# A fused decoder layer on one core: the order of its self-attention stages on POOL, VectorE, ScalarE and TensorE

## The diff under test

The lists of four engines are reordered, and one PSUM bank is exchanged for another:

- The row statistics of the first layer norm (`ln_a` on VectorE, `ln_in` on POOL) are made two tiles ahead and no longer one. `ln_b`, which applies them one tile ahead, opens VectorE's round.
- POOL's round is `norms`, `z_rstd`, `ln_in`, `y_rstd`, `weights`; before it was `ln_in`, `y_rstd`, `norms`, `z_rstd`, `weights`. `y_rstd` moves from the round after `tail_a` into the same round.
- VectorE's `v_bd` moves from before `normalise` to behind it, ahead of `softmax`.
- TensorE's `x_T` moves from behind the transposes `p_T` to ahead of `project`, and ScalarE's to ahead of `y_evac`. The transposed rows go to bank 7 from tile 2 on; the waits follow (`x_T` for the exponential two tiles back, `scores` for the rows' evacuation, `project` no longer).

```diff
--- before.py
+++ after.py
@@ -375,6 +375,9 @@
         def x_bank(t):
             return 0 if later(t, 2) else 1
 
+        def first_x_bank(t):
+            return 7 if later(t, 2) else 0
+
         def b_k(copy, eng, t, c):
 
             eng.wait_ge(b["k"], 2 * t + c + 1)
@@ -506,6 +509,7 @@
                                     pattern=[[-1, P]], channel_multiplier=1).then_inc(consts, 1)
             pool.wait_ge(consts, 11)
             ln_in(0, 0)
+            ln_in(1, 1)
             nc.gpsimd.memset(tri_b[:, :], 1.0).then_inc(consts, 1)
             nc.gpsimd.memset(ones_b[:, :], 1.0)
             nc.gpsimd.memset(blank[:, 0:D], 0)
@@ -561,10 +565,10 @@
                 if isinstance(i, int) and i == T - 1:
                     fetch(0, 0)
                     fetch(1, 1)
-                stage_of(ln_in, i, p, -1)
-                stage_of(y_rstd, i, p, 4)
                 stage_of(norms, i, p, 0)
                 stage_of(z_rstd, i, p, 4)
+                stage_of(ln_in, i, p, -2)
+                stage_of(y_rstd, i, p, 3)
                 stage_of(weights, i, p, 1)
             pipeline(pool, body, A_FIRST, T - 1)
 
@@ -659,7 +663,8 @@
                 if later(t, 2):
                     act.wait_ge(a["q"], 2 * (t - 1))
                     act.wait_ge(a["xlo"], t - 1)
-                nc.scalar.activation(xT[:, p, :], bank[0][:, 0:P], ACT.Copy, scale=g1_sb[:, 0:1]).then_inc(a["xT"], 1)
+                nc.scalar.activation(xT[:, p, :], bank[first_x_bank(t)][:, 0:P], ACT.Copy, scale=g1_sb[:, 0:1])\
+                  .then_inc(a["xT"], 1)
                 act.wait_ge(a["xT"], t + 1)
                 nc.scalar.activation(xT_hi[:, p, :], xT[:, p, :], ACT.Copy).then_inc(a["xhi"], 1)
 
@@ -732,10 +737,10 @@
                     x_T(0, 0)
                 stage_of(squares, i, p, 0)
                 stage_of(q_T, i, p, 1)
+                stage_of(x_T, i, p, -1)
                 stage_of(y_evac, i, p, 3)
                 stage_of(lambda t, q: p_T(t, q, 0), i, p, 2)
                 stage_of(lambda t, q: p_T(t, q, 1), i, p, 2)
-                stage_of(x_T, i, p, -1)
                 stage_of(lambda t, q: exp_half(t, q, 0), i, p, 1)
                 stage_of(lambda t, q: exp_half(t, q, 1), i, p, 1)
                 stage_of(lambda t, q: o_T(t, q, 0), i, p, 2)
@@ -1019,6 +1024,7 @@
 
             dve.wait_ge(x_first, 16)
             ln_a(0, 0)
+            ln_a(1, 1)
             ln_b(0, 0)
             for n in range(SELF_SPLITS):
                 split_slice(n)
@@ -1027,19 +1033,20 @@
             def body(i, p):
                 if isinstance(i, int) and i == 0:
                     x_lo(0, 0)
+                if isinstance(i, int) and i == 2:
+                    dve.wait_ge(x_rest, 16)
                 if isinstance(i, int) and i == 3:
-                    dve.wait_ge(x_rest, 16)
                     dve.wait_ge(w_out, 32)
-                stage_of(ln_a, i, p, -1)
+                stage_of(ln_b, i, p, -1)
                 stage_of(sums, i, p, 0)
+                stage_of(ln_a, i, p, -2)
                 stage_of(tail_b, i, p, 4)
-                stage_of(ln_b, i, p, -1)
                 if isinstance(i, int) and 2 <= 2 * i + 1 < ALL_SPLITS:
                     split_slice(2 * i + 1)
                 stage_of(tail_a, i, p, 3)
-                stage_of(v_bd, i, p, 1)
                 stage_of(x_lo, i, p, -1)
                 stage_of(normalise, i, p, 0)
+                stage_of(v_bd, i, p, 1)
                 stage_of(softmax, i, p, 1)
                 stage_of(tail_c, i, p, 4)
                 if isinstance(i, int) and i == 0:
@@ -1470,11 +1477,11 @@
 
             def x_T(t, p):
                 pe.wait_ge(a["xn"], t + 1)
-                if later(t, 4):
-                    pe.wait_ge(a["yS"], t - 3)
                 if later(t, 1):
                     pe.wait_ge(a["xT"], t)
-                nc.tensor.transpose(bank[0][:, 0:P], xn[:, p, :], ident[:, :]).then_inc(a["xT_ps"], 1)
+                if later(t, 3):
+                    pe.wait_ge(a["exp"], 2 * (t - 2))
+                nc.tensor.transpose(bank[first_x_bank(t)][:, 0:P], xn[:, p, :], ident[:, :]).then_inc(a["xT_ps"], 1)
 
             def qkv(t, p):
                 pe.wait_ge(a["xT"], t + 1)
@@ -1510,6 +1517,7 @@
                 pe.wait_ge(a["qT"], 2 * t + 2)
                 if later(t, 1):
                     pe.wait_ge(a["exp"], 2 * t)
+                pe.wait_ge(a["xT"], T if isinstance(t, int) and t + 3 >= T else t + 3)
                 for h in range(2):
                     M(bank[6 + h][:, :], ident_b[:, :], causal[:, :, :].rearrange("q h k -> q (h k)"), start=True, stop=False)
                 for k in range(NBLK):
@@ -1542,7 +1550,6 @@
 
             def project(t, p):
                 pe.wait_ge(a["oT"], 2 * (t + 1))
-                pe.wait_ge(a["xT"], T if isinstance(t, int) and t >= T - 3 else t + 4)
                 if later(t, 1):
                     pe.wait_ge(a["yS"], t)
                 for k in range(NBLK):
```

## The computation

```python
def _L0_attn_ref(x, g1, Wq, Wkv, Wout, g2):
    xn = layernorm(x, g1)
    q = xn @ Wq.T                       # 16 heads of 64
    kv = xn @ Wkv.T                     # one k and one v head for all
    k, v = (kv[..., :DIM_HEAD], kv[..., DIM_HEAD:])
    q, k = (l2norm(q * SCALE), l2norm(k))
    q, k = (q * srt, k * srt)
    sim = jnp.einsum('bhid,bjd->bhij', q, k)
    sim = jnp.where(causal_mask, max_neg, sim)
    attn = jax.nn.softmax(sim, axis=-1)
    out = jnp.einsum('bhij,bjd->bhid', attn, v)
    out = out.transpose(0, 2, 1, 3).reshape(b, n, HEADS * DIM_HEAD)
    return layernorm(out @ Wout.T, g2)
...
x = _layernorm(x + _L0_attn_ref(x, ...), axis=-1)
```

## Baseline

| | |
|---|---|
| time, median of 3 runs | 898.39 us (897.47 to 901.26) |
| the profiled execution: its time, its span | 900.36 us, 898.6 us |
| busy share of the span: PE, PEld, DVE, ACT, POOL | 92%, 75%, 76%, 67%, 50% |
| `norms` on POOL (L537) | 32 times, 3,092 ns mean, the first at 16.4 us, the last at 331.3 us |
| granted TensorE clock, 240 to 300 us | 1.00 of full speed |
| the chain that ended last, by engine | PE 53%, issue 20%, POOL 13%, DVE 9% |

### One profiled run, no edit

How to read it: one execution, slowest core, us unless ns; L and a number is a source line. 1 busy time by engine, 2 the same in 40 slices (tenths; PEclk the granted TensorE clock), 3 DMA queues, 4 the chain that set the end, 5 groups by cost and what they waited for, 6 DMA issues and landing times.

```text
span 898.6 us, 24475 instructions
## 1 busy us (share of the span) xinstructions
PE 823.7 (92%) x8284; PEld 674.9 (75%) x8284; DVE 679.3 (76%) x2100; ACT 599.5 (67%) x1380; POOL 451.6 (50%) x441
## 2 busy tenths in 40 slices
PE   4798889998999898899999999999999989999996
PEld 3577667776777676688788888888888768978862
DVE  4987788888888886788988888888889975643425
ACT  1576666766676665677677777776767667665645
POOL 5465666666666663222143434444352437774543
PEclk9999999999999999999999999999999999999999
DMA  7399999300000000000000000000000037767746
GB/s 253 67 142 142 139 144 141 44 0 0 0 0 0 0 1 3 5 6 7 5 21 15 18 18 18 18 15 20 12 24 12 19 105 217 230 206 225 211 137 236
DMA packets 69385, 64.66 MB, mean 72 GB/s; under 512 B 5703, under 2 KB 54986, under 8 KB 69169
## 3 DMA queue, kind: packets, MB, share of 16 engines
q1 hardware_dynamic: 62592, 51.42, 29.9%
q0 software_dynamic: 4624, 9.61, 3.0%
q10 hardware_dynamic: 2080, 2.49, 0.9%
HBM read 35.37 MB, written 28.58 MB: 71 GB/s over the span
## 4 chain that ended last, share of the span: by engine, by line
PE 53%; issue 20%; POOL 13%; DVE 9%; ACT 2%; DMA 2%; SPq 0%; POOLq 0%; ACTq 0%; DVEq 0%
PE bank L1466 7%; PE bank L1635 7%; PE bank L1763 6%; PE bank L1659 6%; PE bank L1468 6%; PE bank L1467 6%; POOL rq L537 6%; PE bank L1773 3%; PE bank L1647 3%; POOL PR L542 2%; PE bank L1753 2%; POOL rs L482 2%; POOL rs L547 2%; POOL rs L551 2%; PE bank L1775 1%
## 5 line engine op out<-in xcount | busy, mean ns | idle before, releaser
L398 ACT COPY VBD<-bank 64x512 f32<-64x512 f32 x192 | 111.4, 580 | 32.6 <-PE bank L1468 29.9
L542 POOL TENSOR_TENSOR PR<-PR,rL 128x1024 f32<-128x1024 f32 x32 | 61.2, 1912 | 113.0 <-DVE rL L988 113.0
L574 POOL TENSOR_TENSOR PR<-PR,rL 128x1024 f32<-128x1024 f32 x32 | 60.8, 1899 | 113.1 <-DVE rL L1084 113.1
L537 POOL TENSOR_TENSOR rq<-ssq,mhalf 128x17 f32<-128x17 f32 x32 | 98.9, 3092 | 5.2 <-DVE ssq L950 5.2
L635 POOL DMA_INDIRECT zbuf<-PT,KBD x71 | 69.7, 982 | 41.5 <-ACT PT L883 29.1
L625 POOL DMA_INDIRECT xbuf<-xg,slot x64 | 65.0, 1015 | 35.9 <-DVE xg L1271 23.1
L1397 DVE SCALAR_TENSOR_TENSOR stage<-bank,b_now,early 128x128 f32<-128x128 f32 x142 | 43.4, 346 | 51.5 <-ACT early L875 47.4
L1763 PE MATMUL bank<-xT,w_now 128*128 128x128 f32 x568 | 76.8, 279 | 1.6 <-DMA w_now<-in_wl 1.5
L1635 PE MATMUL bank<-KBD,QT 128*64 128x128 f32 x1024 | 69.9, 278 | 6.6 <-DVE PR L1075 6.6
L1763 PEld LDWEIGHTS bank<-xT,w_now 128*128 128x128 f32 x568 | 73.3, 200 | 2.2 <-issue 2.1
L1635 PEld LDWEIGHTS bank<-KBD,QT 128*64 128x64 f32 x1024 | 55.0, 136 | 22.4 <-issue 20.4
(11 more groups left out here) (254 smaller groups left out, 2392.4 us busy)
## 6 DMA issues: line engine op xcount, KB each, us to landing
w_now<-in_wl SPq DMA_DIRECT2D x71, 256.0 KB
xbuf<-blank SPq DMA_DIRECT2D x1, 17160.0 KB, 133.1
KBD<-xbuf SPq DMA_DIRECT2D x71, 65.0 KB
VBD<-zbuf SPq DMA_DIRECT2D x4, 512.0 KB, 4.9
out<-X SPq DMA_DIRECT2D x8, 256.0 KB, 2.3
cT<-in_ctxT ACTq DMA_DIRECT2D x16, 96.0 KB, 2.0
zbuf<-PT,KBD POOLq DMA_INDIRECT x71, 3.6
wl_sb<-in_wl POOLq DMA_DIRECT2D x1, 1024.0 KB, 9.4
```

The costliest lines, as they stand in the source:

```text
L398: u = copy(VBD[h * SEQ:(h + 1) * SEQ, p, s, lo:lo + blocks, :], bank[CHUNK_BANK[c]][s * SEQ:(s + 1) * SEQ, :].rearrange("k (a d) -> k a d" ...
L537: nc.gpsimd.tensor_tensor(rq[:, :], ssq[:, :], mhalf[:, 0:HEADS + 1], ALU.pow).then_inc(a["pow"], 1)
L542: nc.gpsimd.tensor_tensor(v, v, rL[:, p, :].unsqueeze(2).broadcast_to([P, HEADS, SEQ]), ALU.mult)\
L574: nc.gpsimd.tensor_tensor(v, v, rL[:, p, :].unsqueeze(2).broadcast_to([P, HEADS, SEQ]), ALU.mult)\
```

## Expected

A loop of POOL and VectorE bounds the self-attention round: 1.9 + 0.1 + 3.1 + 0.1 + 3.3 + 0.85, about 9.35 us for 10.0. 28 rounds x 0.65 is 18 us less: 880 us, range 871 to 892.

## On the chip

Run time went up by 1.0%.

| | before | changed |
|---|---|---|
| time, median of 10 runs each on one chip | 899.55 us (897.47 to 904.12) | 909.06 us (908.39 to 912.17) |
| ratio | | 1.0104, 95% interval 1.0084 to 1.0124 |
| the profiled execution: its time, its span | 900.36 us, 898.6 us | 913.25 us, 911.5 us |
| a self-attention round, 175 to 305 us | 9.97 us | 10.54 us |
| the last `norms` power starts at | 331.3 us | 341.8 us |

The change made the kernel 1.0% slower; the forecast was 880 us. Of the 12.9 us between the two spans, 10.5 lie ahead of the last of these powers, so in self-attention.

A forecast was written before the change was run, and what follows sets the result against it.

The forecast's parts named there:

- VectorE's floor of 9.0 us: VectorE's own work in a self-attention round: 10.0 us less the 1.0 us it waits for the second small power.
- The loop of the two engines: POOL's division and norms' power, then VectorE's scaling, copy and softmax sums, releasing the next division: about 9.35 us a round.
- POOL's two small powers: Two powers ahead of the norms' power on POOL; the change takes their 1.0 us out of the loop.
- PE's wait should go: The transpose's 0.91 us wait on PE should vanish, leaving PE's floor at its 9.06 us a round.
- The value-block copy inside the loop: VectorE's 0.84 us copy enters the loop behind the scaling, counted as 0.85 us in the new round.
- the named way to a slower kernel: Squares' sums late, norms no sooner, copy in loop: 0.84 us more a round, about 925 us; slower by over 0.5%: 0.06.

## Looking back

### Why the prediction was wrong

**The main cause.** The new order lets VectorE's `xn` (a 128x128 scaling, SBUF to SBUF) start just behind the start of POOL's softmax division, and it then stands still until the division ends: 1.6 to 2.0 us in place of 0.35. VectorE's list has no wait for another engine left, so these 1.4 us lengthen the round directly. With `xn` alone moved ahead of the softmax sums, clear of the division, and every other part of the change kept, `xn` took 0.35 us, the round fell from 10.54 to 9.39 us and the time was 0.9795 (0.9763 to 0.9826) times that of the kernel before. This move also ends PE's wait for `xn`. The collision without that wait is seen in two kernels on one chip with the transpose put back to its old place, in both of which PE waits 1.2 us a round for bank 7: with `xn` in the division's way the round was 10.54 us (ratio 1.0193), with `xn` behind the sums 9.97 us (1.0020). So this collision, with the wait on PE that came with it, turned a gain of 2% into a loss of 1%.

**The step that failed.** It is VectorE's floor of 9.0 us, the round before less the 1.0 us that VectorE waited. That is the old list with `xn` in its old place, where it ran beside the norms' power and took 0.35 us. The sum has no term for `xn` at its new place, beside the division, and did not ask what POOL does in that moment. With 1.4 us of standing still the list took 10.54 us: VectorE was busy 55.3 of 60 us, and apart from 0.2 or 0.3 us of issue here and there no wait was left in it. The loop of the two engines shows the same: the sums of squares stand behind `xn` on VectorE and the norms' power behind those on POOL, so the norms started 3.26 us behind the start of the division (247.65 - 244.39) where the sum had 1.9 + 0.1. The two other parts of the loop came out as forecast (3.10 us for 3.2, and 4.17 us for 3.3 + 0.85). POOL's two small powers did leave the loop, as forecast.

**PE's wait should go.** The forecast had the 0.9 us for which the transpose waits on PE vanish. It grew to 1.45 us a round, because the transpose was moved forward and `xn` came later. In the changed kernel it was a consequence and not what closed the round: with the transpose put back alone, the wait for `xn` went, one of 1.2 us for bank 7 took its place, and the round stayed at 10.54 us.

**The value-block copy inside the loop.** Priced at 0.85 us, and the named way to a slower kernel was this copy with norms that do not start sooner, at 925 us. The first half of that came true, the norms did start late, though not because the squares were late: the sums waited for `xn`. With the copy put back alone the round was 10.40 us and the ratio 1.0068, so in the changed kernel, where VectorE's list closed the round, its place cost only 0.14 us. Once `xn` was clear of the division the price was about right: from VectorE's answer to the next division 4.43 us passed (253.73 - 249.30), 0.35 of it `xn`, against 3.34 in the kernel before, which leaves about 0.74 us for the copy. No run had the copy put back there.

**The loop itself was sized nearly right.** Forecast 9.35 us a round and 18 us in all; with the collision removed the round measured 9.39 us and the kernel took 881.74 us against 900.88, 19.1 us less. That the two agree so closely is in part luck: that kernel has `xn`'s 0.35 us inside the loop, which the forecast did not, and the forecast's other terms together were 0.3 us too long. With only the two engines' new lists, `xn` behind the sums, the transpose in its old place and the rows in bank 0, it was 9.21 us a round and 0.9800 of the time.

**Two more holds lay behind the first.** With `xn` put merely behind the sums, it took 0.34 us, but PE waited 1.2 us for it, the round was 10.26 us and the ratio stayed at 1.0107. With the transpose also put back behind the softmax transposes, the scores waited 1.2 us for the evacuation of bank 7, the round was 9.97 us and the ratio 1.0020. Each looks, by itself, as if the collision were harmless. What told them apart was naming, in each trace, what PE waited for.

### What to carry to other kernels

When an instruction moves, its duration is not carried along as a constant: ask what GpSimd will be doing at the new place. Keep VectorE's scalings of whole tiles from SBUF to SBUF out of the time of a large GpSimd multiply, and put reductions there, which ran undisturbed. When an engine is given new work or a new order, add up its list anew from rows at the new places, not by taking a wait off the old round. A fix that removes a stall and does not move the time is not evidence against the cause; look which wait has taken its place before the theory is dropped.

### What the runs showed of the hardware

- A `tensor_scalar` of 128x128 from SBUF to SBUF that starts just behind the start of a GpSimd multiply of 128x1024 (1.90 us) ends within 0.1 us of that multiply's end. Started 0.16 us ahead of it, it took 0.25 us, and the multiply its usual 1.90 us.
- A form with two tensor inputs (`scalar_tensor_tensor`) was held as well, 1.85 us. A `tensor_reduce` of 128x1088 was not: 1.29 us beside the division. Nor was a `tensor_scalar` of 128x1: in the kernel before it started 0.61 us into a division and took 0.15 us:

```profile
149.85 0.15 DVE L932 TENSOR_SCALAR ve<-mv 128x1 f32<-128x1 f32 x1
```

- The Trainium skill, "SBUF — State Buffer", section "Who interferes with whom", states this as a rule: VectorE and GpSimd share a port pair, a VectorE instruction takes it in a two-port mode (which `tensor_scalar` can enter) or with two SBUF inputs against a GpSimd operation that reads SBUF, and whichever comes second stands still until the first is done; `tensor_reduce` does not contend on this chip. The traces agree for the division: 1.6 to 2.0 us, 1.85 us and 1.29 us.
- They do not agree for every GpSimd instruction. The norms' power (128x17, 3.1 us) did not hold `xn` in the kernel before: `xn` started 1.53 us into it and took 0.35 us, not the remaining 1.6. Here the measurement decides: what mattered was which GpSimd instruction ran, not that one ran. Nor was the multiply seen to wait when the `tensor_scalar` came first: their records overlap by 0.09 us (244.22 to 244.31), and the multiply took its 1.90 us. What it is in the power that lets `xn` pass, no run shows.
